# Second experts layer of a graph network: slot lists by one-hot matmuls and accumulating stores in place of scattered rows

## The chip, the cores and the metric

One core of one Trainium2 chip runs the whole program. The metric is device time in microseconds (us) of one execution, the median of several. Engines are named as in the profile: PE is TensorE (PEld its weight loads), DVE is VectorE, ACT is ScalarE, POOL is GpSimd and SP is SyncE, which only issues DMAs.

## The reference, cut to what matters

Two layers of a graph network over 3125 nodes of 256 features, each with a message pass over 103125 edges, a mixer and a mixture of experts. The change is in the last part, the second mixture of experts:

```python
x = residual stream                      # 3125 x 256
xn = layernorm(x) * gamma + beta
logits = xn @ Wr + br                    # 3125 x 8
top2 of the logits, weights = softmax over the two
y_e = gelu(xn @ W1[e] + b1[e]) @ W2[e] + b2[e]
out = x + weight_1 * y_(first expert) + weight_2 * y_(second expert)
```

The inner sizes are 256 to 512 to 256, all in float32. 3125 nodes times two picks are 6250 rows of work for the experts.

## The kernel before

The program is eight stages with a barrier between them; each engine has its own instruction stream in each stage, and semaphores order them. Nodes lie as 125 partitions by NT = 25 tiles, handled in NG = 5 groups of GRP = 5. Two stages matter here.

**relations** makes a table `htab` (25,000 rows of 1 KB) that the next stage gathers from. For each of the 25 tiles PE makes four chunks of 512 columns (line 1188), ACT copies two of them (line 1160) and DVE two (line 1211) into one of five buffers of `H`, and SP stores the buffer (line 1137). A buffer is written again only when its store has landed (`stored`). Ahead of these stores SP's queue holds four DMAs that fill the DRAM table `slots` with zeros and with the numbers of dump rows (line 1128), and one that writes an index table (line 1130). The second experts stage needs `slots` to be filled so.

**experts1** runs in these steps:

- Front. DVE normalises a group of five tiles (lines 1745, 1747, 1748) into one of two buffers (`K.xs`, `K.ys`), PE transposes each tile (1657), ACT copies the transposes (1617), PE multiplies by `wr` to get eight logits per node (1664), and DVE adds the bias `brB` tile by tile (1736). ACT keeps a copy of the rows, `rows_node` (1619). The order on PE is five transposed tiles, then five tiles of logits. The weights of all experts (`big`, 9 MB) are loaded by SP meanwhile.
- Router. DVE picks two experts per node (lines 1766 to 1774), two matmuls count the picks ahead of each node (1669, 1670), and DVE works out the slot of each of the 6250 picks (1789 to 1813). The slots of one expert fill whole blocks of 128; there are SLOT_BLOCKS = 56 blocks.
- Scatter. POOL writes the rows of the nodes, each with the number of its output row behind it, into the DRAM table `slots`: 25 indirect DMAs for the first picks, then, when these have landed and DVE has changed the numbers (1822), 25 for the second (line 1598).
- Blocks. For each of the 56 blocks SP loads 128 rows from `slots` (1567, 1571), PE transposes them (1681), DVE copies the expert's W1 to one of two buffers (1831), PE runs the first product (1708), ACT the gelu (1640), PE the second product (1691), DVE adds b2 into one of four buffers of `K.ys` (1841), and POOL scatters the result to the DRAM table `node_ys` (1603).
- End. SP loads `node_ys` back (1577), DVE adds the two results of each node with their weights to `K.X` (1865), and SP stores `K.X` as the output (1583).

`hold` is a semaphore wait that also counts in a second semaphore; `own.link` is a DVE instruction that the next one waits for.

## Time and profile before

| | us |
|---|---|
| median of 3 runs | 3105.78 (3102.8 to 3110.7) |
| the profiled execution, its own time | 3106.63 |
| its span, first to last instruction | 3104.8 |
| stage relations, about | 1400 to 1602 |
| stage experts1: front | 2710 to 2757.4 |
| router | 2757.4 to 2772.4 |
| scatter | 2772.4 to 2855 |
| 56 blocks | 2855 to 3066.2 |
| end | 3066.2 to 3104.8 |

The other stages are not touched. The times in the table are positions in the span, so a stage can be found again in the rows. In a row of the timeline the first number is the start, the second the length of the merged instructions, and what stands in brackets is the idle time of the engine ahead of them with what ended it. "SPq" is the queue of SP: the length of such a row is how long its DMA instructions took to be issued.

### The profile page before, as it was taken

Reading aid. Unit: us, or ns where it says so; the run is one execution under the profiler, and the core shown is the slowest. Engines: PE = TensorE matmul, PEld = TensorE weight load, DVE = VectorE, ACT = ScalarE, POOL = GpSimd, SP = SyncE. Lnnn points to the kernel's source line nnn. Section 1 sums busy time; section 2 is a strip of 40 time slices with the busy share of each in tenths; the row PEclk is TensorE's granted clock in tenths of the full one; section 3 lists DMA queues with packets and bytes.
Section 4 is the critical chain, followed back from the end, with each engine's and each line's share of the span. In section 5 each row is a group of like instructions: output and inputs, shape, how many; then the busy total and the mean of one; then the engine's idle time right before and its main releaser. Section 6 shows DMA issues by size and latency. Waiting matters only on the chain. (4 is left out here: it accounts for less than half of the span.)

```text
span 3104.8 us, 29813 instructions
## 1 busy us (share of the span) xinstructions
PE 1185.3 (38%) x4890; PEld 805.0 (26%) x4891; DVE 1262.0 (41%) x2768; ACT 468.2 (15%) x1463; POOL 1768.7 (57%) x1821
## 2 busy tenths in 40 slices
PE   4580792204330006988972001002044000042995
PEld 3120561002110005973442001001022000041994
DVE  6533433444444355452223343333344333550234
ACT  3230120001000003442221011000011000321441
POOL 3777777777777751000027777777777776325331
PEclk9685555656665556998996555555566555555997
DMA  7566566565665631008455665665665665232225
GB/s 233 199 209 208 202 212 208 202 212 204 206 212 205 206 124 48 0 0 193 145 165 202 208 212 200 211 211 200 212 209 200 212 208 191 60 132 80 72 70 154
DMA packets 182448, 530.96 MB, mean 171 GB/s; under 512 B 70387, under 2 KB 88063, under 8 KB 153293
## 3 DMA queue, kind: packets, MB, share of 16 engines
q1 hardware_dynamic: 90258, 284.94, 25.9%
q0 software_dynamic: 92144, 245.53, 25.4%
q8 instruction: 14, 0.23, 0.0%
q14 instruction: 32, 0.26, 0.0%
HBM read 264.20 MB, written 266.05 MB: 171 GB/s over the span
## 5 line engine op out<-in xcount | busy, mean ns | idle before, releaser
L357 POOL DMA_INDIRECT G<-htab,index_sb x808 | 777.1, 962 | 648.2 <-DMA index_sb<-index 401.9
L357 POOL DMA_INDIRECT G<-btab,index_sb x808 | 777.8, 963 | 260.7 <-issue 245.6
L370 DVE SCALAR_TENSOR_TENSOR G<-G,keep 128x256 f32<-128x256 f32 x808 | 391.9, 485 | 619.8 <-DMA G<-htab,index_sb 576.6
L370 DVE SCALAR_TENSOR_TENSOR G<-G,pen 128x256 f32<-128x256 f32 x808 | 392.3, 485 | 599.2 <-DMA G<-btab,index_sb 553.2
L1188 PE MATMUL PS<-arena,xTs 128*125 128x512 f32 x400 | 178.9, 602 | 9.2 <-ACT arena L1160 9.2
L1603 POOL DMA_INDIRECT node_ys<-ys,XT x56 | 68.6, 1225 | 150.0 <-DVE ys L1841 150.0
L388 PE MATMUL PS<-ident,G 128*128 128x128 f32 x4 | 1.3, 434 | 398.6 <-DVE G L370 398.6
L628 PE MATMUL PS<-arena,ys 128*125 128x256 f32 x100 | 35.0, 501 | 254.3 <-DVE X L700 254.3
L1708 PE MATMUL PS<-xTs,G 128*128 128x128 f32 x896 | 110.3, 277 | 0.0
L1691 PE MATMUL PS<-arena,G 128*128 x448 | 105.8, 379 | 0.0
L1708 PEld LDWEIGHTS PS<-xTs,G 128*128 128x128 f32 x896 | 105.5, 193 | 0.4 <-ACT xTs L1627 0.4
L1598 POOL DMA_INDIRECT slots<-XT,ranki x50 | 59.2, 1184 | 80.6 <-DVE ranki L1813 62.0
L388 PEld LDWEIGHTS PS<-ident,G 128*128 128x128 f32 x4 | 0.6, 204 | 399.7 <-issue 399.7
L953 PE MATMUL PS<-XT,arena 128*128 x800 | 95.4, 280 | 22.0 <-PEq L965 22.0
L953 PEld LDWEIGHTS PS<-XT,arena 128*128 128x128 f32 x800 | 95.2, 197 | 23.1 <-issue 22.1
L1188 PEld LDWEIGHTS PS<-arena,xTs 128*125 128x125 f32 x400 | 74.8, 191 | 98.3 <-issue 98.3
L1211 DVE COPY arena<-PS 125x512 f32<-125x512 f32 x50 | 34.5, 692 | 149.5 <-PE PS L1188 134.8
L628 PEld LDWEIGHTS PS<-arena,ys 128*125 128x125 f32 x100 | 22.4, 240 | 267.1 <-DVE X L700 260.0
L589 PE MATMUL PS<-arena,xTs 128*125 128x256 f32 x100 | 51.6, 669 | 104.5 <-ACT xTs L534 104.5
L962 PE MATMUL PS<-arena 128*125 128x256 f32 x400 | 89.6, 379 | 0.0
L1334 PE MATMUL PS<-ident,ys 128*125 128x128 f32 x25 | 9.1, 442 | 210.9 <-ACT ys L1290 208.6
L1307 ACT COPY arena<-PS 125x256 f32 x25 | 9.3, 372 | 514.8 <-DVE X L1404 514.8
(355 smaller groups left out, 2179.4 us busy)
## 6 DMA issues: line engine op xcount, KB each, us to landing
hist<-G SPq DMA_DIRECT2D x202, 1024.0 KB
htab<-arena SPq DMA_DIRECT2D x25, 896.0 KB
G<-btab,index_sb POOLq DMA_INDIRECT x808, 2.8
G<-htab,index_sb POOLq DMA_INDIRECT x808, 2.8
arena<-in_ffn_W_dram SPq DMA_DIRECT2D x2, 4096.0 KB
slots<-ys SPq DMA_DIRECT2D x4, 1799.0 KB, 31.4
XT<-slots SPq DMA_DIRECT2D x56, 128.5 KB, 2.1
arena<-node_ys SPq DMA_DIRECT2D x10, 560.0 KB
```

Of the source, the lines that this page charges most:

```text
L357: nc.gpsimd.indirect_dma_start(K.G[:, s, :], None, L.table, bass.IndirectOffsetOnAxis(ap=K.index_sb[:, s:s + 1], axis=0)).then_inc(K.lande ...
L370: nc.vector.scalar_tensor_tensor(K.G[:, s, :], K.G[:, (s - 1) % RING, :], L.factor[:, bass.ds(i * RING + s, 1)], K.G[:, s, :], L.op0, L.op ...
L589: nc.tensor.matmul(PS[:P, u % 3, 0:D], K.xTs[:, u, k, :], wv[:, k, :], start=k == 0, stop=False)
L628: last = nc.tensor.matmul(PS[:P, 5 + u % 3, 0:D], K.ys[:, u, k * P:(k + 1) * P], KVW[:, k, :], start=k == 0, stop=k == DK - 1)
L953: last = nc.tensor.matmul(PS[:, j % HR, f * P:(f + 1) * P], W1[e][:, k, f * 128:(f + 1) * 128], XT[:, k, bass.ds((g * GRP + u) * P, P)], s ...
L962: last = nc.tensor.matmul(PS[:P, 5 + u % 3, 0:D], hs[(2 * u + e) % HR][:, f, :], W2[e][:, f, :], start=e == 0 and f == 0, stop=e == 1 and ...
L1188: last_k = nc.tensor.matmul(PS[:P, 2 + c, :], K.xTs[:, u, k, :], W[:, k, c * 512:(c + 1) * 512], start=k == 0, stop=k == DK - 1)
L1211: nc.vector.tensor_copy(H[:, u, c * 512:(c + 1) * 512], PS[:P, 2 + c, :]).then_inc(staged_free if c == 2 else dve_free, 1)
L1598: nc.gpsimd.indirect_dma_start(K.slots, bass.IndirectOffsetOnAxis(ap=slot_i[:, k, t:t + 1], axis=0), rows_node[:, t, :], None).then_inc(sc ...
L1603: nc.gpsimd.indirect_dma_start(K.node_ys, bass.IndirectOffsetOnAxis(ap=rows[u][:, D:ROW].bitcast(I32), axis=0), K.ys[:, u % RING_T, :], No ...
L1691: last_f = nc.tensor.matmul(PS[:, 4 + u % 2, 0:D], hs[u % 2][:, f * 128:(f + 1) * 128], W2[:, bass.ds(e, 1), f * D:(f + 1) * D].rearrange( ...
L1708: last_k = nc.tensor.matmul(PS[:, 2 + u % 2, f * 128:(f + 1) * 128], w1[u % 2][:, k * F + f * 128:k * F + (f + 1) * 128], xT[u % RING_T][: ...
```

## The change

- `slots` and `node_ys` are gone, and with them the filling DMAs and the filled buffer in relations.
- Front: one straight loop over 25 tiles on PE; the logits of tile t-2 follow the transposes of tile t. All logits gather in one bank of PSUM; the bias comes from one matmul ahead (`ones` by a `br` repeated 25 times), and a last matmul of zeros closes the sum. DVE copies all logits at once. SP stores the normalised rows to a DRAM table `xn`, and `K.X` as the first content of the output (`x_kept`); `big` is loaded behind these. DVE waits with a group's buffer for the store of two groups ago.
- Lists: DVE splits each slot into a block (slot >> 7) and a row (slot & 127), and compares each with a range to make one-hot arrays: `in_block` (50 x 56 per partition), the same multiplied by the node's number plus one and by its weight (`ids_weights`), and `in_row` (50 x 128). 50 matmuls add up `in_row` transposed times `ids_weights`: a table of 128 rows by 56 blocks with the node and the weight of every slot. Four small DVE instructions turn it into the gather index `from_i` and the store index `to_i`; an empty slot goes to a dump row past the output.
- Blocks: POOL gathers the rows of a block straight from `xn`, six blocks ahead, and stores the result, which DVE has multiplied by the weight, onto the output with an adding DMA. A store waits for the store two before it. SP lets it go (`may_add`) when the store just before has landed too, if the expert changes there, and at once otherwise.
- The end step is gone: the output is complete when the last adding store has landed. The output tensor has 256 dump rows more.

```diff
@@ relations
-            sp.wait_ge(empty_ready, RING_T)
-            for s in range(RING_T):
-                sp.dma_start(K.slots.rearrange("(a s p) d -> p a s d", s=RING_T, p=BLOCK)[:, :, s, :],
-                             empty[:, s:s + 1, :].broadcast_to([BLOCK, SLOT_BLOCKS // RING_T, ROW])).then_inc(K.slots_empty, 16)
             sp.dma_start(K.index1, K.srcf.bitcast(I32)).then_inc(index_stored, 16)
...
-            own = K.own_v
-            own.eng = v
-            own.link(nc.vector.memset(empty, 0.0))
-            own.link(nc.vector.tensor_copy(K.nrm[:, 4:5], K.parti[:]))
-            for s in range(RING_T):
-                nc.vector.tensor_scalar(empty[:, s, D:ROW].bitcast(I32), K.nrm[:, 4:5], float(2 * N + s * BLOCK), None, ALU.add).then_inc(empty_ready, 1)
             groups(v, group)
...
@@ experts1, SyncE and GpSimd
+            for lo, hi in PARTS:
+                sp.dma_start(K.out3[lo:hi], K.X[lo:hi]).then_inc(x_kept, 16)
+            for g in range(NG):
+                sp.wait_ge(xs_ready, g + 1)
+                for lo, hi in PARTS:
+                    sp.dma_start(K.xn3[lo:hi, g * GRP:(g + 1) * GRP, :], bufs[g % 2][lo:hi]).then_inc(xn_out[g % 2], 16)
             for dst, src in big:
                 sp.dma_start(dst, src).then_inc(loaded_big, 16)
...
+            sp.wait_ge(order_ready, 1)
+            for j in range(1, SLOT_BLOCKS):
+                if j < 3:
+                    sp.wait_ge(added[(j - 1) % 2], 16)
+                else:
+                    landed = sp.value_load(after_i[0:1, j - 1:j], min_val=16, max_val=16 * PAIRS)
+                    sp.wait_ge(added[(j - 1) % 2], landed)
+                sp.sem_inc(may_add, 1)
+            for b in range(2):
+                sp.wait_ge(added[b], 16 * PAIRS)
...
+            nc.gpsimd.iota(dumpi, pattern=[[0, PAIRS], [BLOCK, 2]], base=N + 1, channel_multiplier=1).then_inc(consts, 1)
+            nc.gpsimd.iota(seqi, pattern=[[16, PAIRS], [0, 2]], base=0, channel_multiplier=0).then_inc(consts, 1)
+            for b in range(2):
+                pool.wait_ge(xn_out[b], 16 * len(PARTS) * len(range(b, NG, 2)))
+            pool.wait_ge(x_kept, 16 * len(PARTS))
+            pool.wait_ge(table_ready, 1)
+            def gather(j):
+                nc.gpsimd.indirect_dma_start(rows[:, j % TURN, :], None, K.xn, bass.IndirectOffsetOnAxis(ap=from_i[:, j:j + 1], axis=0)
+                                             ).then_inc(rows_in[j % TURN], 16)
+            for j in range(AHEAD):
+                gather(j)
+            for j in range(SLOT_BLOCKS):
+                if j + AHEAD < SLOT_BLOCKS:
+                    if j + AHEAD >= TURN:
+                        pool.wait_ge(rowT_psum, j + AHEAD - TURN + 1)
+                    gather(j + AHEAD)
+                pool.wait_ge(y_out, j + 1)
+                if j > 1:
+                    pool.wait_ge(added[j % 2], j // 2 * 16)
+                if j > 0:
+                    pool.wait_ge(may_add, j)
+                nc.gpsimd.indirect_dma_start(K.out, bass.IndirectOffsetOnAxis(ap=to_i[:, j:j + 1], axis=0),
+                                             K.ys[:, j % RING_T, :], None, compute_op=ALU.add).then_inc(added[j % 2], 16)
...
@@ experts1, TensorE
+            nc.tensor.matmul(PS[:P, 4, 0:NT * E8], K.ones[0:1, 0:P], br, start=True, stop=False)
+            for t in range(NT):
+                if t % GRP == 0:
+                    pe.wait_ge(xs_ready, t // GRP + 1)
+                if t >= 4:
+                    pe.wait_ge(xt_free, t - 3)
+                for k in range(DK):
+                    last_k = nc.tensor.transpose(PS[:, t % 4, k * P:(k + 1) * P], bufs[t // GRP % 2][:P, t % GRP, k * 128:(k + 1) * 128], K.ident[:P, :P])
+                last_k.then_inc(xt_psum, 1)
+                if t >= 2:
+                    logits(t - 2)
+            logits(NT - 2)
+            logits(NT - 1)
+            nc.tensor.matmul(PS[:P, 4, 0:NT * E8], K.zeros[0:1, 0:P], br, start=False, stop=True).then_inc(lg_psum, 1)
...
+            for c in range(2 * NT):
+                if c % NT == 0:
+                    pe.wait_ge(onehots_ready, c // NT + 1)
+                last_c = nc.tensor.matmul(PS[:, 6, 0:2 * SLOT_BLOCKS], in_row[:, c, :], ids_weights[:, c].rearrange("p a j -> p (a j)"),
+                                          start=c == 0, stop=c == 2 * NT - 1)
+            last_c.then_inc(table_psum, 1)
+            pe.wait_ge(experts_ready, 1)
...
@@ experts1, VectorE
+            for g in range(NG):
+                buf = bufs[g % 2]
+                if g >= 2:
+                    v.wait_ge(xt_psum, (g - 1) * GRP)
+                    v.wait_ge(xn_out[g % 2], 16 * len(PARTS) * (g // 2))
+                for u in range(GRP):
+                    t = g * GRP + u
+                    own.step(nc.vector.tensor_scalar(buf[:P, u], K.X[:P, t, :], K.rstd[:P, t:t + 1], K.nmr[:P, t:t + 1], ALU.mult, ALU.add))
                 own.settle()
                 own.link(nc.vector.tensor_tensor(buf[:P], buf[:P], spread_group(gamma_beta[:, 0:D]), ALU.mult))
                 nc.vector.tensor_tensor(buf[:P], buf[:P], spread_group(gamma_beta[:, D:2 * D]), ALU.add).then_inc(xs_ready, 1)
...
+            for b in scan:
+                link(nc.vector.memset(b[:, 0:PAD, :], 0.0))
+            for b in escan:
+                link(nc.vector.memset(b[:, 0:EPAD], 0.0))
+            v.wait_ge(lg_psum, NT + 1)
+            link(nc.vector.tensor_copy(lgs, PS[:P, 4, 0:NT * E8].rearrange("p (t e) -> p t e", e=E8)))
...
+                link(nc.vector.tensor_copy(slot_i[:, k * NT:(k + 1) * NT], slotf))
+            link(nc.vector.tensor_scalar(blk_i, slot_i, 7, None, ALU.logical_shift_right))
+            link(nc.vector.tensor_scalar(rowin_i, slot_i, BLOCK - 1, None, ALU.bitwise_and))
+            link(nc.vector.tensor_copy(blkf, blk_i))
+            link(nc.vector.tensor_copy(rowinf, rowin_i))
+            v.wait_ge(exp_gives, 1)
+            link(nc.vector.tensor_scalar(m1, ee, 1.0, None, ALU.add))
+            link(nc.vector.reciprocal(w2[:, 0:NT], m1))
+            link(nc.vector.tensor_tensor(w2[:, NT:2 * NT], w2[:, 0:NT], ee, ALU.mult))
+            over_blocks = lambda c: c.unsqueeze(2).broadcast_to([P, 2 * NT, SLOT_BLOCKS])
+            link(nc.vector.tensor_tensor(in_block, over_blocks(blkf), rowf[:P, 0:SLOT_BLOCKS].unsqueeze(1).broadcast_to([P, 2 * NT, SLOT_BLOCKS]), ALU.is_equal))
+            v.wait_ge(x_kept, 16 * len(PARTS))
+            link(nc.vector.tensor_tensor(ids_weights[:, :, 0, :], in_block, over_blocks(id2), ALU.mult))
+            link(nc.vector.tensor_tensor(ids_weights[:, :, 1, :], in_block, over_blocks(w2), ALU.mult))
+            for k in range(2):
+                half = slice(k * NT, (k + 1) * NT)
+                nc.vector.tensor_tensor(in_row[:, half, :], rowinf[:, half].unsqueeze(2).broadcast_to([P, NT, BLOCK]),
+                                        rowf[:P].unsqueeze(1).broadcast_to([P, NT, BLOCK]), ALU.is_equal).then_inc(onehots_ready, 1)
             link(nc.vector.tensor_tensor(block_cmp, blocks_upto[0:1].unsqueeze(1).broadcast_to([1, SLOT_BLOCKS, E8]),
                                          rowf[0:1, 0:SLOT_BLOCKS].unsqueeze(2).broadcast_to([1, SLOT_BLOCKS, E8]), ALU.is_le))
             link(nc.vector.tensor_reduce(expert_f, block_cmp, AX, ALU.add))
             link(nc.vector.tensor_scalar(expert_f, expert_f, float(E8 - 1), None, ALU.min))
...
+            link(nc.vector.tensor_copy(expert_i, expert_f))
+            v.sem_inc(experts_ready, 1)
+            link(nc.vector.tensor_tensor(differs[:, 0:SLOT_BLOCKS - 1], expert_f[:, 1:SLOT_BLOCKS], expert_f[:, 0:SLOT_BLOCKS - 1], ALU.not_equal))
+            link(nc.vector.tensor_copy(block_cmp[:, :, 0], seqi))
+            link(nc.vector.scalar_tensor_tensor(after_i[:, 0:SLOT_BLOCKS - 1], differs[:, 0:SLOT_BLOCKS - 1], 16.0, block_cmp[:, 0:SLOT_BLOCKS - 1, 0],
+                                                ALU.mult, ALU.add))
+            v.sem_inc(order_ready, 1)
+            v.wait_ge(table_psum, 1)
+            link(nc.vector.tensor_copy(found, PS[:, 6, 0:SLOT_BLOCKS]))
+            link(nc.vector.tensor_scalar(from_i, found, -1.0, 0.0, ALU.add, ALU.max))
+            link(nc.vector.scalar_tensor_tensor(to_f, found, 0.0, dump, ALU.is_equal, ALU.mult))
+            link(nc.vector.scalar_tensor_tensor(to_i, found, -1.0, to_f, ALU.add, ALU.add))
+            v.sem_inc(table_ready, 1)
+            link(nc.vector.tensor_copy(wslot, PS[:, 6, SLOT_BLOCKS:2 * SLOT_BLOCKS]))
...
+            def result(j, u, pair, early):
+                e = expert_of(j)
+                hold(v, K, y_psum, j + 1)
+                if not early:
+                    hold(v, K, added[u % 2], (pair - 1) * 16)
                 nc.vector.tensor_tensor(K.ys[:, u % RING_T, :], PS[:, 4 + u % 2, 0:D], b2[:, bass.ds(e, 1), :].rearrange("p a d -> p (a d)"),
-                                        ALU.add).then_inc(y_out, 1)
+                                        ALU.add).then_inc(y_biased, 1)
+                hold(v, K, y_biased, j + 1)
+                nc.vector.tensor_scalar(K.ys[:, u % RING_T, :], K.ys[:, u % RING_T, :], wslot[:, bass.ds(j, 1)], None, ALU.mult).then_inc(y_out, 1)
...
```

## Rows read from the trace of the kernel before

**Rows 1.** Windows: busy us of PE, PEld, DVE, ACT, POOL, clock, DMA share, GB/s

```profile
2710.00:2758.00 48.00, 32.21 (x152) 31.77 (x152) 29.72 (x75) 16.50 (x32) 0.35 (x2) 0.50 0.54 203
...
2740.00:2750.00 10.00, 8.38 (x41) 8.25 (x40) 7.12 (x17) 3.34 (x7) 0.00 (x0) 0.50 0.00 0
...
2772.40:2855.00 82.60, 0.00 (x0) 0.00 (x0) 3.42 (x7) 0.00 (x0) 59.19 (x50) 0.50 0.31 82
2855.00:3066.20 211.20, 211.08 (x1456) 195.97 (x1456) 60.99 (x109) 86.05 (x281) 66.81 (x55) 0.99 0.22 68
3066.20:3104.80 38.60, 0.00 (x0) 0.00 (x0) 20.62 (x51) 0.00 (x0) 1.80 (x2) 0.55 0.85 256
```

**Rows 2.** Timeline of relations: the filling DMAs, the first store, the tiles around it

```profile
1403.80 24.30 SPq L1128 DMA_DIRECT2D slots<-ys  x4
...
1441.50 7.03 PE L1188 MATMUL PS<-arena,xTs 128*125 128x512 f32 x16
...
1442.25 55.08 SPq L1137 DMA_DIRECT2D htab<-arena  x22
...
1457.26 1.07 ACT L1160 COPY arena<-PS 125x512 f32<-125x512 f32 x2 [14.82 <-DMA htab<-arena]
...
1467.28 7.03 PE L1188 MATMUL PS<-arena,xTs 128*125 128x512 f32 x16
```

**Rows 3.** Timeline of experts1: the front's first instructions, and the router's first

```profile
2715.80 0.59 PE L1648 MATMUL PS<-arena,ones 1*128 1x8 f32 x2 [84.86 <-DMA wphi<-in_gamma_beta_dram]
...
2718.00 1.70 DVE L1745 TENSOR_SCALAR xs<-X,rstd,nmr 125x256 f32<-125x256 f32 x5 [0.18 <-DVE pen L1730]
2719.74 1.49 DVE L1747 TENSOR_TENSOR xs<-xs,wphi 125x1280 f32<-125x1280 f32 x1
...
2722.90 2.34 PE L1657 MATMUL PS<-ident,xs 125*128 125x125 f32 x10 [6.51 <-DVE xs L1748]
...
2757.39 0.36 DVE L1766 TENSOR_REDUCE t<-arena 125x25 f32<-125x200 f32 x1
```

**Rows 4.** Timeline of the router: its two matmuls, its last instruction

```profile
2762.21 1.03 PE L1669 MATMUL PS<-pen 125*125 125x200 f32 x2 [5.17 <-DVE pen L1774]
...
2763.04 0.87 PE L1670 MATMUL PS<-pen,ones 125*125 125x200 f32 x2
...
2772.16 0.18 DVE L1813 CAST ranki<-pen 125x25 int32<-125x25 f32 x1
```

**Rows 5.** Timeline of PE: the first block, and two blocks late in the loop

```profile
2855.11 1.20 PE L1681 MATMUL PS<-ident,XT 128*128 128x128 f32 x4 [91.20 <-DMA XT<-slots]
...
2856.28 3.02 PE L1708 MATMUL PS<-xTs,G 128*128 128x128 f32 x16
...
3042.34 1.95 PE L1708 MATMUL PS<-xTs,G 128*128 128x128 f32 x16
...
3046.07 1.95 PE L1708 MATMUL PS<-xTs,G 128*128 128x128 f32 x16
```

**Rows 6.** Groups by line in the 56 blocks: busy, mean ns, idle before and its releasers

```profile
L1603 POOL DMA_INDIRECT node_ys<-ys,XT x55 | 67.6, 1230 | 149.2 <-DVE ys L1841 149.2
...
L1831 DVE COPY G<-arena 128x1028 f32 x54 | 37.6, 697 | 76.7 <-ACT G L1640 46.4 <-issue 30.2
L1841 DVE TENSOR_TENSOR ys<-PS,arena 128x256 f32<-128x256 f32 x55 | 23.4, 425 | 112.7 <-PE PS L1691 112.7
```

**Rows 7.** Line 719, row gathers of the same size: durations in ns, landing in us

```profile
L719 POOL DMA_INDIRECT G<-hist,end_i x50: 945/949/1159, 1121.3 to 2672.5; - x50
...
DMA to landing us min/median/max: 2.7/2.7/2.9
```

**Rows 8.** Line 1603, the plain stores of blocks: their landing

```profile
DMA to landing us min/median/max: 2.4/2.7/3.6
```

**Rows 9.** Timeline of the end: the last store, the first load back

```profile
3067.78 0.97 POOL L1603 DMA_INDIRECT node_ys<-ys,XT  x1 [0.75 <-DVE ys L1841]
3070.26 8.23 SPq L1577 DMA_DIRECT2D arena<-node_ys  x20
```

More of the change, by code:

```diff
@@ L42 @@
 RING_T = 4
+AHEAD = 6
 ROW = D + 1
@@ L1540, in experts1 @@
     spread_group = lambda r: r[:P].unsqueeze(1).broadcast_to([P, GRP, D])
-    def groups(eng, one):
-        with eng.Fori(0, NG // 2) as h:
-            one(h * 2, K.xs)
-            one(h * 2 + 1, K.ys)
-        one(NG - 1, K.xs)
-    block_of = lambda table, j: table[bass.ds(j * BLOCK, BLOCK), :]
+    bufs = (K.xs, K.ys)
     TURNS = SLOT_BLOCKS // TURN
@@ L1600, in _ @@
-            with pool.Fori(0, TURNS) as i:
-                for u in range(TURN):
-                    hold(pool, K, y_out, i * TURN + u + 1)
-                    nc.gpsimd.indirect_dma_start(K.node_ys, bass.IndirectOffsetOnAxis(ap=rows[u][:, D:ROW].bitcast(I32), axis=0),
-                                                 K.ys[:, u % RING_T, :], None).then_inc(stored[u], 16)
+            nc.gpsimd.iota(dumpi, pattern=[[0, PAIRS], [BLOCK, 2]], base=N + 1, channel_multiplier=1).then_inc(consts, 1)
@@ L1728, in _ @@
             link(nc.vector.tensor_copy(partf, K.parti[:]))
+            link(nc.vector.tensor_copy(dump, dumpi))
             link(nc.vector.tensor_scalar(before, rowf, partf, None, ALU.is_gt))
+            for k in range(2):
+                link(nc.vector.tensor_scalar(id2[:, k * NT:(k + 1) * NT], K.node[:P], 1.0, None, ALU.add))
             v.wait_ge(loaded, 16 * len(loads))
-            v.sem_inc(lg_free, GRP)
-            def logits(g):
-                for u in range(GRP):
-                    hold(v, K, lg_psum, g * GRP + u + 1 + GRP)
-                    nc.vector.tensor_tensor(tile_of(lgs, g * GRP + u), PS[:P, 4 + u % 3, 0:E8], brB, ALU.add).then_inc(lg_free, 1)
-            def front(g, buf, first):
-                if not first:
-                    v.wait_ge(xt_psum, g * GRP)
-                    hold(v, K, rows_kept, g - 1)
+            for g in range(NG):
[3 more added lines that the diff above has]
+                    v.wait_ge(xn_out[g % 2], 16 * len(PARTS) * (g // 2))
                 for u in range(GRP):
                     t = g * GRP + u
-                    own.step(nc.vector.tensor_scalar(buf[:P, u], tile_of(K.X[:P], t), col(K.rstd, t), col(K.nmr, t), ALU.mult, ALU.add))
+                    own.step(nc.vector.tensor_scalar(buf[:P, u], K.X[:P, t, :], K.rstd[:P, t:t + 1], K.nmr[:P, t:t + 1], ALU.mult, ALU.add))
                 own.settle()
@@ L1748, in front @@
                 nc.vector.tensor_tensor(buf[:P], buf[:P], spread_group(gamma_beta[:, D:2 * D]), ALU.add).then_inc(xs_ready, 1)
-            front(0, K.xs, True)
-            front(1, K.ys, True)
-            with v.Fori(1, NG // 2) as h:
-                own.loop(h, 1, 2 * (GRP + 1))
-                logits(h * 2 - 2)
-                front(h * 2, K.xs, False)
-                logits(h * 2 - 1)
-                front(h * 2 + 1, K.ys, False)
-            own.left(NG // 2 - 1)
-            logits(NG - 3)
-            front(NG - 1, K.xs, False)
-            logits(NG - 2)
-            logits(NG - 1)
-            v.wait_ge(lg_free, NT + GRP)
+            for b in scan:
[4 more added lines that the diff above has]
+            link(nc.vector.tensor_copy(lgs, PS[:P, 4, 0:NT * E8].rearrange("p (t e) -> p t e", e=E8)))
             def largest(m, pick):
@@ L1852, in one @@
                         weights(j + 1, u + 1)
-                    if u:
-                        result(i, u - 1)
-                    elif not first:
-                        result(i - 1, TURN - 1)
+                    if not (first and u == 0):
+                        result(j - 1, u + TURN - 1, i * (TURN // 2) + (u - 1) // 2, first and u <= RING_T)
             turns(v, one)
-            result(TURNS - 1, TURN - 1)
-            for g in range(NG):
-                v.wait_ge(ys_in[g], 32 * len(PARTS))
-                for k, (weight, done) in enumerate(((m1, first_added), (m2, out_ready))):
-                    for t in range(g * GRP, (g + 1) * GRP):
-                        if k:
-                            v.wait_ge(first_added, t + 1)
-                        nc.vector.scalar_tensor_tensor(K.X[:P, t, :], ys_node[:, k, t, :], weight[:, t:t + 1], K.X[:P, t, :],
-                                                       ALU.mult, ALU.add).then_inc(done, 1)
+            result(SLOT_BLOCKS - 1, TURN - 1, PAIRS - 1, False)
 def program(nc, out, ins):
```

164 lines of the change are left out of this document (50 added, 114 removed).

## The prediction, made before the changed kernel was run

> **What bounds the kernel now.** I read the busy shares by stage first, since the change touches one stage and the head of another [rows 1]. In the front PE is busy 32.2 of 48 us, all of it at the lower of its two clocks (granted 0.50, 1.2 GHz). During the scatter PE, DVE and ACT do nothing: POOL issues 50 indirect DMAs, and for 82.6 us nothing else moves the program on. In the 56 blocks PE is busy without a gap at 2.4 GHz. In the last 38.6 us only DMAs and DVE work. So three stretches wait for data to be moved in DRAM, and one is bound by PE. Then I read the timeline at the seams for what releases whom, the groups by line for durations, and the landing times of single DMAs.
>
> **Relations.** SP needs 24.3 us to issue the filling of `slots`, and gets to the first store of `htab` only at 1442.25 [rows 2]. PE starts its sixth tile at 1441.50; its buffer is the first one again, so ACT waits 14.8 us for that store. A tile takes 7.03 and follows the one before within some 0.05. Without the stall the tile that starts at 1467.28 would start two tiles after 1441.50, at 1455.7. With the filling gone the first store goes out when the first tile is done, some 25 us before its buffer is wanted, and all the rest of the stage moves up: -11.6. If SP were held up again (the index table's DMA is still ahead of the stores), this gain is 0.
>
> **Front.** DVE had waited for the bias matmul (2715.80), and starts at 2718.00 [rows 3]. Now it needs only the small loads that released that matmul; its own small instructions (some eight at about 0.2) fit in front of them. It starts near 2715.75, 2.25 earlier, and so does PE's chain, 2720.65 for 2722.90. From there PE had 25 tiles of transposes and logits and was through at 2757.04 (the router starts at 2757.39 behind a 0.17 us add and its release): 34.1 us, of which some 0.7 were gaps where DVE or the order held it. The new order has the same matmuls; I take 33.4. The new closing matmul of 200 columns costs up to 1.0 (1.03) [rows 4], the copy of all logits 0.37 for the 0.17 of the last add. Router start: 2720.65 + 33.4 + 1.0 + 0.5 = 2755.6, -1.8. DVE's new wait for the store of `xn` is hidden: a group costs 1.70 + 1.49 + 1.49, 4.8 with gaps, PE eats one in 6.7, so a store has about 2 us beyond a plain landing of 2.7 to be late in. If it is later, each us is lost at most three times.
>
> **Router.** Its chain stays. The memsets that leave it and the weights (three small instructions) stood where DVE waited for the second counting matmul (2763.04 + 0.87), so moving them gives nothing. The last slot is ready at 2772.34 [rows 4], now 2770.55.
>
> **Lists.** These are new on the path, all on DVE and PE. Seven small instructions: 1.6. `in_block` and the two products have 2800 elements per partition; 1280 cost 1.49 [rows 3], so 3.26 each, 9.9 with gaps. The first half of `in_row` has 3200: 3.75. PE can start at 2785.8; the second half and the expert table run beside it. 50 matmuls of 112 columns: at 2.4 GHz the nearest row has 8 of 128 columns in 1.95 [rows 5], 0.244 each; at 1.2 GHz one of 200 columns takes 0.83 (2762.21 to 2763.04) [rows 4], 0.46 for 112. PE comes from idleness. The first block began so too: its 16 records took 3.02 for 1.95, and with the transposes ahead that is about 3 us at the low clock. So 7 matmuls at 0.46 and 43 at 0.235 make 13.3; bounds 11.8 (all fast) and 23 (all slow). I take 13.3, because these matmuls resemble the ones that raised the clock there. Table at 2799.1, four small instructions and their releases 1.1: 2800.2. Then two gathers, 1.25 apart, must land: a gather of this size lands in 2.7 [rows 7] and its release takes 0.4. PE has rows 0 and 1 at 2804.5 and starts the first product at 2805.1 instead of 2856.28 [rows 5]: -51.2 in all, -49.4 without the front's share. The weights' loads now start behind `xn`, near 2745; before, all loads begun at 2710 were over by 2740, when the DMA share is 0.00 [rows 1], so they are in by some 2775, 25 us before they are needed.
>
> **Blocks.** PE's pitch is 3.73 (3042.34 to 3046.07) [rows 5]; it stays if nobody else needs more. DVE: 0.70 + 0.43 [rows 6] plus a multiply of the bias add's size or less, 0.4, plus a wait; it had over 2 us idle per block. POOL: a gather 0.95 [rows 7], 0.3 to the next instruction, an adding store. No row shows an adding DMA. Below, it is issued like a plain one, 1.23 [rows 6], above, twice that, as each row is both read and written. With 0.3 to 0.5 for the waits POOL needs 2.8 to 4.2 per block. I take 1.5 and 3.2: under 3.73. Landing: a plain store 2.4 to 3.6 [rows 8]; above, a gather's landing and the slowest store's in turn, 6.3. I take 4.5. Two in flight need landing plus release (0.5) within two pitches, 7.46: enough even at 6.3. At the seven changes of expert a store waits for the one just before, about 5.0 for 3.73; K.ys has four buffers, so PE does not see it. SP's steps for `may_add` are one small load each. Loop: 0, up to 0.5 x 56 = 26 if POOL takes 4.2.
>
> **End.** From PE's last matmul (3066.19) the program takes 38.6 us more [rows 1, 9]. Now: 0.4 release, 0.43 add, 0.1, 0.4 multiply, 0.8 to POOL's start (as 3066.98 to 3067.78), landing 4.5, 0.3 to close: 6.9. -31.7, between -29.9 and -33.8 by the landing's bounds. The `K.X` store moved to the front is 3.2 MB at a time when SP's stores have nobody waiting but `xn`.
>
> **Sum.** -11.6 - 1.8 - 49.4 + 0 - 31.7 = -94.5. The profiled span 3104.8 becomes 3010.3, its own time 3106.63 becomes 3012.1. That execution was 0.85 above the median; on the median 3105.78 the forecast is 3011.
>
> **Rivals.**
> - *POOL or the adding store sets the pitch.* POOL is idle for 149 of 211 us in the loop, which speaks against it; that it gets twice the DMAs, one of an unseen kind, for it. At pitch 4.0 to 4.4: +15 to +37, 3026 to 3048. Chance 0.18.
> - *DVE's copies hold up POOL's descriptor work.* Stores beside the copy of W1 took 1.23 on average, the last ones without it 0.97 [rows 6, 9]. If each of the two DMAs lost the whole copy (0.70) and the new multiply (0.4) once per block, POOL would need 3.2 + 1.1 = 4.3 and the pitch would grow by 0.6: +32, 3043. The rows show a quarter of a us, not 0.7. Chance 0.06. The Trainium skill, page "SBUF — State Buffer", section "Who interferes with whom", says that a DVE instruction in a two-port mode and a GpSimd instruction fully block each other, and counts descriptor generation in; by that rule it would come out at this rival, and the trace agrees with its direction only.
> - *PE's clock rises in the front.* Then DVE binds it: five groups of 4.8 from 2715.75 and 5 us of the last group's work end at 2745, 10 us earlier: 3001. Against it: PE was 32.2 of 48 us busy there and stayed at 0.50 all along [rows 1], with these same matmuls. Chance 0.08. The Trainium skill, page "TensorE: Matmul & The Clock Gate", section "Part 1: The HAM clock gate", says that sustained matmul activity releases the throttle; by that rule the new loop without gaps would be this rival, and the trace does not bear it out for matmuls of 8 columns.
> - *The list matmuls stay at 1.2 GHz:* +9.7, 3021. Chance 0.08.
> - *The change doesn't do what it says in relations:* SP is still late, +11.6, 3023. Chance 0.03.
> - *Slower than before: the adding store lands very late.* With two in flight the pitch is (landing + 0.5) / 2. It eats all 94.5 when the pitch is 3.73 + 1.69 = 5.42, a landing of 10.3 us, nearly three times the slowest plain one. At 11 us it would be 3126. Chance 0.03.
>
> **How the numbers follow.** Forecast 0.54, the rest as above. The forecast with its own small errors is 3003 to 3020; the slow-clock list and the POOL rivals carry the range up to 3046, the faster front down to 2998. What is left out is the slower half of the late landings and a few mishaps together. A measurement of this kernel tells 0.3% (9 us) from no change; every case but the last is beyond it: faster 0.96, same 0.01, slower 0.03.
>
> **What would show it.** In the profile after: no ACT wait on `htab` in relations, and the stage 11 to 12 us shorter; the front at clock 0.50 and about 35 us from PE's first transpose; DVE's one-hot instructions at about 3.3 and 3.7; 50 list matmuls in 13; first product some 51 us nearer to the stage's start; PE's pitch 3.73 with POOL busy two thirds; adding stores landing under 6.3; 7 us behind the last matmul. Wrong would make it a pitch above 3.8, a PE wait on `y_out` or on `rows_in` in the loop, or a list matmul group above 20.

## The result, and the profile after

The changed kernel takes 3022.22 us (median of 4 runs, 3019.35 to 3028.19) beside 3104.74 (3102.8 to 3110.7) for the kernel before on the same chip: a ratio of 0.9734, 95% interval 0.9712 to 0.9755. That is 82.5 us less; the forecast was 94.5 less and 3011, with a range of 2998 to 3046. The profiled execution took 3019.35 us, its span 3017.5, so the spans differ by 87.3.

The windows below cut the changed kernel's span: relations from PE's first transpose to the next stage's first gather, gather1 to ends1 up to the last stage's first load, then the last stage's front, router, lists, blocks, last store with its landing, and close. Columns: stretch, its length, PE's busy time (instructions), granted clock, DMA share, GB/s.

```profile
1401.70:1591.49 189.79, 180.31 (x450) 0.97 0.42 137
1591.49:2700.59 1109.10, 167.80 (x586) 0.54 0.58 196
2700.59:2744.63 44.04, 31.52 (x154) 0.50 0.63 211
2744.63:2759.34 14.71, 1.70 (x4) 0.50 1.04 395
2759.34:2794.79 35.45, 15.56 (x105) 0.64 0.11 40
2794.79:3004.83 210.04, 210.03 (x1453) 0.99 0.44 68
3004.83:3010.30 5.47, 0.00 (x0) 0.87 0.43 48
3010.30:3017.50 7.20, 0.00 (x0) 0.50 0.00 0
```

The same stretches of the kernel before were 201.64 and 1107.20 (first transpose at 1400.90, the next stage's first gather at 1602.54, the last stage's first load at 2709.74), then 47.65, 14.95, 83.94, 209.91 and, from PE's last matmul to the end, 38.61 [rows 3 to 5]. Two rows of this table were not in the forecast. The last one: from 3010.30 on there is no engine work and no transfer, and the program still takes 7.2 us to end. And the front, which gained 3.6 and not 1.8, at the same clock of 0.50.

DVE's timeline in the last stage, with the idle time ahead of an instruction and its releaser in brackets (answers [rows 3]; the lower part has no counterpart before):

```profile
2705.74 1.71 DVE L1726 TENSOR_SCALAR xs<-X,rstd,nmr 125x256 f32<-125x256 f32 x5 [1.10 <-DMA wphi<-in_gamma_beta_dram]
...
2719.21 1.70 DVE L1726 TENSOR_SCALAR xs<-X,rstd,nmr 125x256 f32<-125x256 f32 x5 [4.04 <-DMA xn<-xs]
...
2761.05 3.07 DVE L1788 TENSOR_TENSOR G<-route,keep 125x2800 f32<-125x2800 f32 x1
...
2770.37 6.89 DVE L1794 TENSOR_TENSOR XT<-route,keep 125x3200 f32<-125x3200 f32 x2
```

DVE begins 5.1 us behind the stage's first load (8.3 before), and then stands still for 4.04 us until the first `xn` store has landed. The one-hot instructions are a little cheaper than the forecast's 3.26 and 3.75.

PE and SP in the same stage (answers [rows 3 to 5]):

```profile
2710.53 4.22 SPq L1548 DMA_DIRECT2D xn<-xs  x2
...
2724.02 0.68 PE L1642 MATMUL PS<-ident,xs 125*128 125x125 f32 x2 [2.86 <-DVE xs L1729]
...
2773.92 14.42 PE L1657 MATMUL PS<-X,XT 125*128 125x112 f32 x100 [22.78 <-DVE XT L1794]
```

The adding store in the 56 blocks (answers [rows 6, 8]): its duration in ns (least, median, most), what its engine waited for ahead of it, and its landing.

```profile
L1589 POOL DMA_INDIRECT out_dram<-ys,route x56: 1552/1588/2098, 2803.1 to 3006.5; - x56
...
  DMA out_dram<-ys,route: 18.6, 15
  SPq L1558: 18.0, 11
...
DMA to landing us min/median/max: 3.7/3.8/4.3
```

And the end (answers [rows 9]): the last store, then, by the line of the `with` that opens the block, the instructions of its close, with duration in ns and start.

```profile
3006.53 1.55 POOL L1589 DMA_INDIRECT out_dram<-ys,route  x1 [0.30 <-issue]
```

```profile
L1538 POOLq DRAIN  x1: 11132/11132/11132, 3006.2 to 3006.2; - x1
L1538 SPq COMPARE_BRANCH  x1: 46/46/46, 3010.4 to 3010.4; - x1
L1538 SPq DRAIN  x1: 7/7/7, 3010.6 to 3010.6; - x1
L1538 SPq EVENT_SEMAPHORE  x1: 17/17/17, 3017.5 to 3017.5; - x1
```

SP has seen all stores landed at 3010.3 and is through at 3010.6. The program ends when POOL's closing drain does, 3006.23 + 11.13 = 3017.36. In the kernel before the same drain took 9.79 us from 3067.7 and lay under the reload:

```profile
L1558 POOLq DRAIN  x1: 9792/9792/9792, 3067.7 to 3067.7; - x1
```

### The profile page after: what moved, and what is told of

Read it like the earlier page. It is cut to its first block and busy times, and to the rows that moved or that the text cites. A ratio compares the mean times of both kernels' runs of the same rounds, so it can differ in the third digit from the quotient of the medians.

```text
span 3017.5 us, 29887 instructions
## 1 busy us (share of the span) xinstructions
PE 1204.9 (40%) x4992; PEld 821.5 (27%) x4993; DVE 1277.9 (42%) x2761; ACT 461.9 (15%) x1458; POOL 1795.2 (59%) x1829
## 5 line engine op out<-in xcount | busy, mean ns | idle before, releaser
L1589 POOL DMA_INDIRECT out_dram<-ys,route x56 | 92.0, 1643 | 53.3 <-DMA out_dram<-ys,route 18.6
L1575 POOL DMA_INDIRECT XT<-xn,route x56 | 55.8, 997 | 105.3 <-DVEq L1813 88.6
L1182 PEld LDWEIGHTS PS<-arena,xTs 128*125 128x125 f32 x400 | 74.0, 189 | 87.3 <-issue 87.3
```

Of the source, the lines that this page charges most:

```text
L1182: last_k = nc.tensor.matmul(PS[:P, 2 + c, :], K.xTs[:, u, k, :], W[:, k, c * 512:(c + 1) * 512], start=k == 0, stop=k == DK - 1)
L1575: nc.gpsimd.indirect_dma_start(rows[:, j % TURN, :], None, K.xn, bass.IndirectOffsetOnAxis(ap=from_i[:, j:j + 1], axis=0)).then_inc(rows_i ...
L1589: nc.gpsimd.indirect_dma_start(K.out, bass.IndirectOffsetOnAxis(ap=to_i[:, j:j + 1], axis=0), K.ys[:, j % RING_T, :], None, compute_op=ALU ...
```

## The experiments

Medians and ratios are beside runs of the kernel before on the same chip; the first four experiments shared one, the next four another, the last two a third. Because the stages ahead of the last one moved by some us from kernel to kernel with no edit in them, the medians do not tell edits of a few us apart (the changed kernel itself has a ratio of 0.9734 on its first chip and 0.9752 on the last), and stretches of the profiled execution are the finer measure, one profile for each kernel: "relations" is from its first transpose to the next stage's first gather, "middle" from there to the last stage's first load, "last stage" from that load to the end.

| kernel | median | ratio (95%) | relations | middle | last stage |
|---|---|---|---|---|---|
| before (its first profile) | 3104.74 | | 201.64 | 1107.2 | 395.1 |
| changed | 3022.22 | 0.9734 (0.9712 to 0.9755) | 189.79 | 1109.1 | 316.9 |
| pool_waits_landed | 3024.53 | 0.9756 (0.9742 to 0.9769) | 189.47 | 1110.3 | 318.2 |
| no_closing_drain | 3015.75 | 0.9730 (0.9716 to 0.9743) | 189.26 | 1110.9 | 310.1 |
| x_store_late | 3020.72 | 0.9742 (0.9729 to 0.9756) | 189.69 | 1112.5 | 313.3 |
| warm_matmuls | 3023.36 | 0.9751 (0.9737 to 0.9764) | 189.26 | 1112.9 | 317.9 |
| slots_filled_again | 3033.01 | 0.9789 (0.9776 to 0.9803) | 201.18 | 1111.4 | 316.9 |
| one_store_in_flight | 3076.32 | 0.9926 (0.9913 to 0.9940) | 189.62 | 1112.8 | 370.6 |
| plain_stores | 3011.90 | 0.9714 (0.9699 to 0.9729) | 189.69 | 1105.5 | 316.2 |
| bias_per_tile | 3025.86 | 0.9761 (0.9746 to 0.9776) | 189.45 | 1109.5 | 319.5 |
| changed_again | 3026.15 | 0.9752 (0.9738 to 0.9765) | 190.09 | 1111.1 | 317.3 |
| three_edits | 3014.52 | 0.9711 (0.9698 to 0.9724) | 189.93 | 1113.3 | 305.0 |

**The end: POOL waits for its stores before it leaves the block.**

```diff
+            for b in range(2):
+                pool.wait_ge(added[b], 16 * PAIRS)
```

> The changed kernel, with one edit: after its last adding store POOL waits until all of them have landed before it leaves the block. In the changed kernel POOL begins its closing drain right behind the last store (3006.2 us) and ends it at 3017.35, 11.1 us later, while the data has landed at 3010.3. Theory A (the drain's length depends on what is still under way when it begins): begun at about 3010.7 it takes about 1.6 us, as the drain of gather1's carry does behind a wait for its DMA, and the span ends near 3012.5, 5 us earlier. Rival B (the drain's length is fixed by the number of DMAs that POOL has issued since the last drain): it takes 11.1 us again and the span ends near 3022, 4 us later. Rival C (it ends a fixed time behind the last DMA issued): the span stays at 3017.5.

```profile
3006.84 1.55 POOL L1589 DMA_INDIRECT out_dram<-ys,route  x1 [0.30 <-issue]
```

```profile
L1538 POOLq COMPARE_BRANCH  x1: 41/41/41, 3010.7 to 3010.7; - x1
L1538 POOLq DRAIN  x1: 9197/9197/9197, 3010.8 to 3010.8; - x1
```

Theory A is wrong: with everything landed the drain still takes 9.2 us. Its 11.13 us in the changed kernel are the same thing: 1.85 of them pass until the last store's issue is over (3008.08), and 9.28 remain. Rival B had the direction (the end came 2.4 us later behind the last store than in the changed kernel, not 4), and rival C is wrong, since the end did not stay. That the length follows the number of indirect DMAs of the block is not shown either. Three other blocks of the changed kernel close so:

```profile
L144 POOLq DRAIN  x1: 8161/8161/8161, 63.2 to 63.2; - x1
...
L1246 POOLq DRAIN  x1: 1608/1608/1608, 2630.0 to 2630.0; - x1
...
L1410 POOLq DRAIN  x1: 6466/6466/6466, 2660.7 to 2660.7; - x1
```

The first is setup, with 25 row gathers, the last of them issued until 64.33, so 7.0 us are left; the second gather1, with 808 row gathers and 1.6 us; the third ends1, with 25 again, of whose 6.5 us 3.6 still wait for issues and 2.9 are left. Behind the end of the last issue the last block's drain took 9.2 us with plain stores and with one store in flight as well. What sets the 9.2 stays open.

**The end without the drain.**

```diff
-    with nc.Block() as block:
+    with nc.Block(no_gpsimd_drain=True) as block:
```

> The changed kernel, with one edit: the last block is closed without GpSimd's drain; SyncE still waits until both counts of adding stores are complete. Theory (the drain alone sets the end behind the last landing): SyncE's last wait passes at 3010.3 as before and the span ends 0.3 to 0.7 us behind it, near 3010.8, 6.7 us earlier; the median falls from 3022 to about 3015. Rival (something else in the program's close takes that time, so that the drain only lies beside it): the end stays above 3015.

```profile
L1538 SPq COMPARE_BRANCH  x1: 46/46/46, 3009.4 to 3009.4; - x1
```

The last store was issued at 3005.66, SP's wait passed at 3009.4, and the span ended at 3009.9: 4.2 us behind the last store's issue for 11.0 in the changed kernel. So the drain alone was the missing part of the end term: 6.7 us.

**The front: the `K.X` stores behind the `xn` stores.**

```diff
-            for lo, hi in PARTS:
-                sp.dma_start(K.out3[lo:hi], K.X[lo:hi]).then_inc(x_kept, 16)
             for g in range(NG):
...
+            for lo, hi in PARTS:
+                sp.dma_start(K.out3[lo:hi], K.X[lo:hi]).then_inc(x_kept, 16)
             for dst, src in big:
```

> The changed kernel, with one edit: the two stores of K.X into the output are issued behind the ten stores of xn, ahead of the weight loads, not ahead of the first xn store. Theory (the 3.2 MB of K.X are ahead of the first xn store, whose issue took 4.22 us, so that DVE waited 4.04 us for its buffer and PE 2.86 us for DVE): DVE's wait before the third group falls to under 0.5 us, PE has no gap there, and the router starts 2.9 us earlier; nothing waits for x_kept later on, as its last bytes land well ahead of 2773. Rival (the first xn store is slow by itself, being the first of the queue): DVE's wait stays near 4 us and nothing moves. Second rival: the stores now delay the weight loads or the one-hot lists' write into K.X, and what the front wins is lost there.

SP's timeline in this kernel:

```profile
2715.72 0.79 SPq L1546 DMA_DIRECT2D xn<-xs  x2
```

The first `xn` store is issued in 0.79 us and not 4.22, DVE has no wait for it left, and PE no gap over 0.2 us. From the first load to the first counting matmul it is 45.45 us, 48.86 in the changed kernel: 3.4 won, and kept to the end (313.3 for 316.9). Neither rival is seen: the list matmuls begin 69.93 behind the first load (73.33), and no wait for `x_kept` or a weight appears.

**The lists: matmuls ahead of them.**

```diff
+            for c in range(WARM):   # 70
+                nc.tensor.matmul(PS[:, 0, 0:128], K.zeros[:, 0:128], K.zeros[:, 0:128], start=True, stop=True)
```

> The changed kernel, with one edit: behind the two counting matmuls PE runs 70 matmuls of 128 columns on zeros, 20 to 22 us, while DVE builds the one-hot lists; their result is used by nobody. In the changed kernel the 50 list matmuls took 14.42 us, the first 6.2 us of them at a granted clock of 0.50 and the rest at 0.94 to 1.00. Theory (the clock follows what PE did before): all 50 run at the high clock, in 11.8 us, and the first product comes 2.6 us earlier. Rival (the clock falls again in the gap between the last of the 70 and the first list matmul, or never rises for zeros): 14.4 us or more, and nothing is gained; should the 70 outlast DVE, the lists start late.

PE's busy time and granted clock in six stretches of this kernel; the 70 matmuls run from 2754.00 to 2771.95, the list matmuls from 2777.01 to 2790.99:

```profile
2754.00:2758.00 4.00, 4.00 (x20) 0.50 1.02 416
...
2762.00:2766.00 4.00, 4.00 (x39) 1.00 0.73 299
...
2770.00:2774.00 4.00, 1.95 (x18) 1.00 0.00 0
2774.00:2777.00 3.00, 0.00 (x0) 0.76 0.00 0
2777.00:2779.00 2.00, 1.99 (x9) 0.50 0.00 0
...
2781.00:2783.00 2.00, 2.00 (x13) 0.65 0.00 0
```

The clock does rise for matmuls on zeros, to 2.4 GHz, but they were over 5.06 us too early (they ran faster than reckoned): in that gap it fell back to 1.2 GHz, and the 50 list matmuls paid for the climb again, 13.98 us; the nine kernels without matmuls ahead of them took 13.29 to 14.52, so nothing is gained. The rival of the gap was right. The version with 92 is below.

**Relations: the filling back.** The four stores and DVE's six instructions that the change removes, writing a table that nobody reads.

```diff
+            sp.wait_ge(empty_ready, RING_T)
+            for s in range(RING_T):
+                sp.dma_start(K.slots.rearrange("(a s p) d -> p a s d", s=RING_T, p=BLOCK)[:, :, s, :],
+                             empty[:, s:s + 1, :].broadcast_to([BLOCK, SLOT_BLOCKS // RING_T, ROW])).then_inc(K.slots_empty, 16)
             sp.dma_start(K.index1, K.srcf.bitcast(I32)).then_inc(index_stored, 16)
```

> The changed kernel, with the old filling of a slot table put back into relations: DVE's memset, copy and four small instructions, and SyncE's four large stores of them into a table in DRAM ahead of its index and htab stores. Nothing reads the table. Theory (the forecast's first term): SyncE's first htab store is late again, ACT waits for it once, and the next stage's first gather comes 11.6 us later than in the changed kernel, counted from the first transpose of relations; the whole kernel is 11.6 us slower. Rival (the gain of 11.85 between the two traces had another source, such as a shift of the stages): the distance stays within 1 us.

SP's timeline, then two waits of the stage (us in total, times, longest):

```profile
1402.63 24.98 SPq L1127 DMA_DIRECT2D slots<-ys  x4
...
1437.97 6.99 SPq L1136 DMA_DIRECT2D htab<-arena  x10
```

```profile
ACT arena L1159 <- DMA htab<-arena: 14.6, 1, 14.6
DVE arena L1210 <- DMA htab<-arena: 14.4, 1, 14.4
```

Both come back, and the stage is 201.18 us for 189.79: 11.4. In the changed kernel SP issues its first `htab` store at 1414.65 and the two waits are absent. The term is shown.

**One adding store in flight.**

```diff
-                if j > 1:
-                    pool.wait_ge(added[j % 2], j // 2 * 16)
+                if j > 0:
+                    pool.wait_ge(added[(j - 1) % 2], (j + 1) // 2 * 16)
```

> The changed kernel, with one edit: every adding store waits on POOL until the store just before it has landed, at every block and not only where the expert changes. Landing was 3.8 us in the median beside a pitch of 3.73. Theory (the second store in flight is what keeps the store off the pitch): the pitch becomes landing plus release, 3.85 to 4.0, so the loop grows by 7 to 15 us, and the last store, which went out 1.86 us behind the one before, goes out 3.8 behind it, 2 us more; 9 to 17 us slower in all. Rival (a landing is mostly under the pitch, the four buffers of K.ys take the rest): the loop keeps 3.73 and only the 2 us at the end are lost.

POOL's timeline of late blocks, and one row of PE:

```profile
2951.57 1.59 POOL L1589 DMA_INDIRECT out_dram<-ys,route  x1 [1.75 <-issue]
2953.46 1.28 POOL L1575 DMA_INDIRECT XT<-xn,route  x1 [0.30 <-issue]
2956.16 1.59 POOL L1589 DMA_INDIRECT out_dram<-ys,route  x1 [1.42 <-issue]
...
2960.77 1.59 POOL L1589 DMA_INDIRECT out_dram<-ys,route  x1 [1.55 <-SPq L1558]
```

```profile
2956.57 0.44 PE L1669 MATMUL PS<-ident,XT 128*128 128x128 f32 x2 [0.90 <-DMA XT<-xn,route]
```

The last stage grew by 53.7 us, far above my 9 to 17. The direction was right, the size not: a store starts 4.6 us behind the one before, so beyond the landing of 3.8 another 0.8 passes until POOL issues the next, and I had counted 0.1. What the 0.8 is made of is not shown: in pool_waits_landed POOL's branch behind the same wait was at 3010.7, some 0.1 behind a landing of 3.8. The gathers stand behind the waiting store in POOL's queue, so PE ends up waiting for rows (29.8 us in 34 waits) and not for `K.ys`. The second store in flight is what the whole block stage stands on.

**Plain stores in place of adding ones.**

```diff
-                                             K.ys[:, j % RING_T, :], None, compute_op=ALU.add).then_inc(added[j % 2], 16)
+                                             K.ys[:, j % RING_T, :], None).then_inc(added[j % 2], 16)
```

> The changed kernel, with the sum left out of its stores: they write each row in place of adding to it, so the output lacks the other terms; count, size, targets and waits are the same. It shows what adding costs. Theory: an adding store is issued in 1.59 us and lands in 3.8; a plain one in 1.2 to 1.3 and 2.7 to 3.0, as in the kernel before. The pitch of 3.73 does not move, and the end moves by 0.3 at most, since POOL's closing drain is what ends the program. Rival (the adding stores cost the loop time, by POOL or by traffic): the loop gets shorter by more than 3 us.

```profile
L1589 POOL DMA_INDIRECT out_dram<-ys,route x56: 969/1129/1297, 2795.9 to 2999.1; - x56
...
DMA to landing us min/median/max: 2.4/2.6/3.0
```

So adding costs 0.46 us of issue by the medians (1.588 for 1.129), some 0.6 by the stores with no DVE copy beside them (1.55 to 1.59 for 0.97), and 1.2 us of landing. The output of this kernel is incomplete. The last stage is 316.2 for 316.9: the loop does not gain, as the theory has it, and the end moves by 0.6, twice what it allows, as the last store is over that much sooner and the drain counts from there. The median is some 10 us under its neighbours of the same chip, but the profile finds that ahead of the last stage (it begins at 2693.3; the other kernels without the filling are at 2699.8 to 2707.7), in code that is the same. Why is open.

**The bias tile by tile again** (the new order of PE kept):

```diff
+                if t >= 3:
+                    pe.wait_ge(lg_free, t - 2)
                 for k in range(DK):
-                    last_k = nc.tensor.matmul(lg, K.xTs[:, t % GRP, k, :], wr[:, k, :], start=False, stop=False)
+                    last_k = nc.tensor.matmul(PS[:P, 4 + t % 3, 0:E8], K.xTs[:, t % GRP, k, :], wr[:, k, :], start=k == 0, stop=k == DK - 1)
...
+                if g >= 2:
+                    add_bias(g - 2)
```

> The changed kernel, with the logits' bias added as before: each tile's logits are a closed sum in one of three PSUM places, DVE adds the bias tile by tile in groups behind its own front work, and PE waits for a place to be free. Order of PE, xn stores and all else stay as changed. In the changed kernel a tile took PE 1.155 us, in the kernel before 7.13 us for five, 1.43 each; the forecast counted 33.4 us for all 25. Theory (the single closing bias is what freed PE): a tile costs 1.3 to 1.43 again and the router starts 3 to 6 us later. Rival (the interleaved order of transposes and logits freed PE): a tile stays near 1.16 and the router starts within 1 us.

From the first load to the first counting matmul it is 51.2 us for 48.86: 2.3 more. PE's tile costs the same 1.16 within a group, and what comes back are gaps where PE waits for DVE's next group, 2.47, 1.48 and 1.47 us, where the changed kernel has one of 2.86. One of them:

```profile
2734.64 0.68 PE L1643 MATMUL PS<-ident,ys 125*128 125x125 f32 x2 [1.48 <-DVE ys L1737]
```

In the kernel before, the bias made PE wait inside the 7.13 us of a group:

```profile
2734.78 1.82 PE L1664 MATMUL PS<-arena,xTs 128*125 128x8 f32 x8 [0.81 <-DVE arena L1736]
```

So both theories hold in part: the single bias saves gaps, and the tile stays at 1.16 without it. Of the 0.27 us between 1.43 and 1.16, 0.16 is this wait; the other 0.11 goes with the new order, which no run takes back by itself.

**The changed kernel again, and three edits together** (the block closed without the drain, `K.X` stored late, 92 matmuls on zeros).

> The changed kernel once more, unedited, as the measure for the version beside it on the same chip. From the eight profiles so far the last stage begins anywhere from 2693 to 2706 us with nothing ahead of it edited. Theory (the wider spread of the changed kernel, 3019 to 3028, comes from the stages ahead): its median lies within 0.2% of 3022, and the distance from the first load of the last stage to the end is again 316.9 us within 1. Rival (the last stage itself varies): that distance differs by more than 2 us.

> The changed kernel with three edits together: the last block closed without GpSimd's drain, the two K.X stores issued behind the xn stores, and matmuls on zeros ahead of the list matmuls, now 92 and not 70, so that they reach to within half a us of the first list matmul (with 70 there was a gap of 5.06 us, in which the granted clock fell from 1.00 to 0.50). Theory: the front gains 3.4, the lists 2.4 (50 matmuls in 11.8 to 12.0 us at a clock of 1.00), the end 7.4; from the first load of the last stage to the end 303.7 for 316.9, and the median 13 us below that of the changed kernel, near 3009. Rival for the lists: the clock falls in any gap, 14 us again. Rival for the front: the weight loads, now begun later, are late for the first block, and PE or DVE waits for them.

The last stage of the changed kernel repeats within 0.4 us, so it is not what varies; its median, 3026.15, is 0.13% off the first. The three edits take 12.3 us off the last stage, 3.4 in the front, 2.2 in the lists and 6.7 in the end, against an expected 13.2, and the median goes from 3026.15 to 3014.52 on the same chip, not to the 3009 expected, as the changed kernel had itself come out 4 higher. In PE's timeline the list matmuls now run at 2.4 GHz, 11.42 us for 13.55 in the changed kernel beside it; the gap ahead of them is 1.64 us, and the rival that any gap loses the clock is wrong:

```profile
2754.69 21.37 PE L1656 MATMUL PS<-zeros 128*128 128x128 f32 x184
2777.70 11.42 PE L1660 MATMUL PS<-X,XT 125*128 125x112 f32 x100 [1.64 <-DVE XT L1797]
```

Of the kernels that leave nothing out this has the lowest ratio, 0.9711 of the one before, against 0.9752 for the changed kernel beside it.

## Why the forecast was right, and where it was off

The direction and the range held, and so did the mechanism in relations, lists and blocks; two steps failed, what closes the end and a store wait in the front that was called hidden. The median was 11 us low, and some of the closeness is luck: the front won more than its term and the end less. By its steps, from the profiled spans:

| step | forecast | measured |
|---|---|---|
| relations | -11.6 | -11.85 (put back: +11.4) |
| front | -1.8 | -3.6 |
| lists (router and its weights included) | -49.4 | -48.7 |
| blocks | 0 | +0.1 |
| end | -31.7 | -25.9 |
| nothing else | 0 | +2.7 (start of relations 0.8, middle 1.9) |
| sum | -94.5 | -87.3 |

- **Relations.** Right, and shown by putting the part back.
- **Front.** The term was mis-sized in both directions. "The new order has the same matmuls; I take 33.4": in truth a tile takes PE 1.16 us, 28.9 for 25, where the old kernel took 7.13 for five (its groups began at 2729.32 and 2736.45), 0.81 of them waiting for DVE's bias. The start was off as well: PE's first transpose came 3.2 us nearer to the first load (9.97 for 13.16), not 2.25. "DVE's new wait for the store of `xn` is hidden" was wrong: the wait is 4.04 us and costs PE 2.86. I had priced the store by a plain landing of 2.7 and set the 3.2 MB of `K.X` aside as having "nobody waiting but `xn`", which was the one that mattered. x_store_late shows it.
- **Lists.** The sum is right within 1 us, the parts within 1.1: one-hots 3.07 and 3.45 for 3.26 and 3.75, the 50 matmuls 14.42 for 13.3. The climb to 2.4 GHz came after 6.2 us, where I took 3 from the first block [rows 5]; the matmuls behind it were cheaper than the 0.235 taken (0.228 each in three_edits), and in other runs of the same code the 50 took down to 13.29, so 13.3 lies at the edge of what came. The rival of a list at 1.2 GHz throughout (its price 9.7) did not come.
- **Blocks.** The pitch is 3.73 to the digit. The adding store is issued in 1.59 us (1.5 taken) and lands in 3.8 (4.5 taken). The rival that POOL sets the pitch was nearer than its idle time of 53 us suggests: with one store in flight the stage grows by 53.7.
- **DVE's copies hold up POOL.** They do, and by more than the averages of the prediction tell. Here is a store of the kernel before with the copy beside it, then one of plain_stores:

```profile
2886.94 0.70 DVE L1831 COPY G<-arena 128x1028 f32 x1 [0.70 <-issue]
2887.04 1.45 POOL L1603 DMA_INDIRECT node_ys<-ys,XT  x1 [2.54 <-DVE ys L1841]
```

```profile
2855.92 1.26 POOL L1589 DMA_INDIRECT out_dram<-ys,route  x1 [1.34 <-DVE ys L1833]
...
2856.36 0.70 DVE L1822 COPY G<-arena 128x1028 f32 x1 [0.72 <-issue]
```

  In the kernel before, 47 stores began while a copy ran, and each ended 0.83 to 0.87 us behind the end of that copy, whatever its own length (1.16 to 1.45). In plain_stores a copy began 0.22 to 0.48 us into 47 stores, and each ended 0.11 to 0.13 behind the copy. So such a store stands still until the copy is over; "a quarter of a us, not 0.7" was the part of the copy that was left, taken for a weak effect. The Trainium skill, page "SBUF — State Buffer", section "Who interferes with whom", has a two-port DVE instruction and GpSimd fully block each other; these rows agree. The adding stores of the changed kernel meet it less: those that began while a copy ran took up to 2.10 us and mostly ended 1.45 to 1.48 behind it, most of those in which the copy began later took 1.59 or less, as those without a copy did (1.55 to 1.59). The rival did not come because stores and copies lay so, and because POOL had 53 us to spare, and not because the effect is small; its chance of 0.06 rested on the misreading.
- **The clock in the front.** It stayed at 0.50, which is 1.2 GHz, in the changed kernel, and in x_store_late too, where nothing interrupts PE. PE's busy time and clock there:

```profile
2715.70:2745.00 29.30, 29.05 (x150) 0.50 0.55 184
```

  The Trainium skill, page "TensorE: Matmul & The Clock Gate", section "Part 1: The HAM clock gate", has sustained matmul activity release the throttle. These matmuls of 125 and 8 columns, 29.05 us of 29.30, do not bear it out; the matmuls of 128 columns on zeros do.
- **The late landings.** The price of a landing of 11 us was added up wrongly: a pitch of 5.75 is 2.02 more, 113 us in 56 blocks, and gives 3124, not 3126. Landings took 4.3 at most, and nothing hangs on it.
- **End.** This is the step that failed in size: 12.7 us behind PE's last matmul, where it said 6.9. Up to the last landing it was fair (5.5 for 6.6, the landing being 3.8 for 4.5). "0.3 to close" left out POOL's drain, which in the kernel before lay hidden under the reload that the change removes. The trace of before had it, 9.8 us long: when cover goes, everything that lay under it has to be priced again.

Between the profiled -87.3 and the medians' -82.5 lie the run-to-run differences: the changed kernel's profiled execution was 2.9 below its median, and that of the kernel before 1.9 above. Ahead of the last stage, the middle varied from 1105.5 to 1113.3 in the kernels after, though nothing in it was edited; what moves it is open.

## What to carry to other kernels

When a change takes away the last wait of a program, look in the trace for what else ends under it: here a closing drain of POOL, 7 us, free as long as a reload covered it. A store that is "moved to where nobody waits" still stands ahead of the next store in its queue, and a DVE buffer may hang on that one. Where an in-order queue holds gathers and stores, a store's landing plus its release is compared with the pitch, and one more in flight was worth 53.7 us beside a last stage of 317 here. Where two engines may block each other, take the instructions one by one against the end of the other's: the average of many partial overlaps looks like a weak effect.

## What the runs showed of the hardware

- The drain of POOL at the end of a block took 9.2 us with every DMA landed (112 indirect DMAs in it), 1.6 in a block with 808 row gathers, and 0.03 in one without any.
- A plain indirect store that began while a DVE copy of 128 x 1028 ran ended 0.83 to 0.87 us behind the copy's end (kernel before, 47 stores); with the copy begun 0.22 to 0.48 us into it, 0.11 to 0.13 behind (plain_stores, 47 stores).
- An indirect DMA that adds was issued in 1.59 us (median) and landed in 3.8; one of the same shape that writes, 1.13 and 2.6, and 0.97 with no DVE copy beside it.
- With one adding store in flight, stores started 4.6 us apart for a landing of 3.8.
- The granted clock rose 6.2 us after the list matmuls began and fell within the 5.06 us in which PE had nothing; a gap of 1.64 us left it at 1.00. Fifty matmuls of 112 columns took 11.42 us at 2.4 GHz and 13.29 to 14.52 with the climb.
- A 0.64 MB store of `xn` was issued in 0.75 to 0.79 us when little was ahead of it and in 4.22 behind 3.2 MB.
